# Two-buffered norms between phases, and a selective scan with part of its rows spread by DMA, a quarter of its input products on GpSimd and its convolution on TensorE

## The edit

A new `RowNorm` has two buffers for everything and a shift that lets ScalarE apply the norm (`xn = x * rdev - mean * rdev`). `between` is unrolled instead of looped, loads all eight groups of the node values ahead, adds beta on GpSimd, takes exponentials and logarithms of the softplus for all groups at the end, and computes the convolution on TensorE with four diagonal matrices. It also stores B and C to memory (`bc_dram`). In the scan the C rows of odd states and the B rows of each fourth state come from there by a DMA that reads one row into all 128 partitions; the product of each fourth state with u is GpSimd's; `hs` and `bu` have three buffers. The core of the diff:

```diff
+class RowNorm:                                  # stats, mean_var, var_eps, dev, rdev, shift: two of each
+    def shifts(self, nc, dve, j):
+        nc.vector.scalar_tensor_tensor(out=self.shift[j % 2][:, :], in0=self.mean_var[j % 2][:, :, 0], scalar=-1.0,
+                                       in1=self.rdev[j % 2][:, :], op0=ALU.mult, op1=ALU.mult
...
 def between(...)
   @block.tensor
+                def convolve(j):
+                    at = j // 2 * (S + D_CONV - 1) + j % 2 * HALF
+                    pe.wait_ge(u_out, j + 1)
+                    wait(pe, conv_out, j)
+                    for k in range(D_CONV):
+                        mm = nc.tensor.matmul(banks[:, conv_bank, :], diag[:, k, :], scan["u_flat"][:, at + k:at + k + HALF],
+                                              start=(k == 0), stop=(k == D_CONV - 1))
+                    mm.then_inc(conv_done, 1)
...
+                for j in range(NG):
                     if x_ln:
                         pe.wait_ge(x_normed, j + 1)
+                        wait(pe, xT_copied, j - 1)
...
+                    if add_node and j + 2 < NG:
+                        turn_node(j + 2)
                     if scan:
                         pe.wait_ge(xT_copied, j + 1)
+                        wait(pe, taken, j)
...
+                        if j > 0:
+                            convolve(j - 1)
   @block.vector
+                def add(j):
+                    node_ln.inverse(nc, dve, j)
...
+                    for t in range(4):
+                        op = nc.vector.scalar_tensor_tensor(
+                            out=scaled[at][:, t, :], in0=tiles(t), scalar=node_ln.mean_var[at][:, t, 0:1],
+                            in1=gb[:, 0, :], op0=ALU.subtract, op1=ALU.mult)
...
+                    dve.wait_ge(biased, j + 1)
+                    for t in range(4):
+                        row = xres[:, 4 * j + t, :]
+                        op = nc.vector.scalar_tensor_tensor(
+                            out=row, in0=scaled[at][:, t, :], scalar=node_ln.rdev[at][:, t:t + 1], in1=row,
+                            op0=ALU.mult, op1=ALU.add)
   @block.scalar
+                def normalise(j):
+                    act.wait_ge(x_ln.shift_ready, j + 1)
+                    wait(act, xT_done, j - 1)
+                    for t in range(4):
+                        op = nc.scalar.activation(xn[j % 2][:, t, :], xres[:, 4 * j + t, :], ACT.Identity,
+                                                  scale=x_ln.rdev[j % 2][:, t:t + 1], bias=x_ln.shift[j % 2][:, t:t + 1])
...
+                for j in range(NG):
+                    more = j + 1 < NG
+                    if add_node and more:
+                        node_ln.root(nc, act, j + 1)
+                    if x_ln:
+                        if not add_node and more:
+                            x_ln.root(nc, act, j + 1)
+                        normalise(j)
+                        if scan and j > 0:
+                            take(j - 1)         # Relu and Abs of delta, copies of u, B and C
+                        if scan and j > 1:
+                            take_conv(j - 2)
+                        if add_node and more:
+                            x_ln.root(nc, act, j + 1)
+                        copy_turned(j)
+                if scan:
...
+                    for b in range(B):
+                        nc.scalar.activation(mag[:, b, :], mag[:, b, :], ACT.Exp, scale=-1.0).then_inc(emag_ready, 1)
+                    for b in range(B):
+                        nc.scalar.activation(mag[:, b, :], mag[:, b, :], ACT.Ln, bias=ones[:, :]).then_inc(log_ready, 1)

 def selective_scan(...)
+        def on_pool(g):
+            return g % 4 == 3
+        def c_by_dma(g):
+            return g % 2 == 1
   @block.sync
+                def rows_of(g, first):
+                    b, n = g // N, g % N
+                    return scan["bc_dram"][first + n:first + n + 1, b * S:(b + 1) * S].to_broadcast([P, S])
+                def load_c(g):
+                    wait(sp, hc_ready, g - 3)
+                    sp.dma_start(c_dma[g // 2 % 2][:, :], rows_of(g, N)).then_inc(c_loaded[g // 2 % 2], 16)
+                for four in range(B * N // 4):
+                    wait(sp, pool_bu_ready, four - 1)
+                    sp.dma_start(b_dma[four % 2][:, :], rows_of(4 * four + 3, 0)).then_inc(b_loaded[four % 2], 16)
+                    load_c(4 * four + 1)
+                    load_c(4 * four + 3)
   @block.vector
-                    wait(dve, hc_ready, g - 1)
-                    nc.vector.tensor_tensor_scan(hs[g % 2][:, :], decay[g % 2], bu[g % 2][:, :], 0.0,
+                    wait(dve, hc_ready, g - 2)
+                    nc.vector.tensor_tensor_scan(hs[g % 3][:, :], decay[g % 2], bu[g % 3][:, :], 0.0,
   @block.gpsimd
+                def pool_bu(g):
+                    pool.wait_ge(b_loaded[g // 4 % 2], 16 * (g // 8 + 1))
+                    wait(pool, h_ready, g - 2)
+                    nc.gpsimd.tensor_tensor(bu[g % 3][:, :], b_dma[g // 4 % 2][:, :], u_of(g // N), ALU.mult
+                                            ).then_inc(pool_bu_ready, 1)
                 for g in range(B * N):
                     b, n = g // N, g % N
+                    if on_pool(g + 2):
+                        pool_bu(g + 2)
                     pool.wait_ge(h_ready, g + 1)
...
-                    if b < B - 1 and 6 <= n < 6 + CONV_STEPS:
-                        conv_step(b + 1, n - 6)
```

More of the change, by code:

```diff
@@ L1101, in between @@
         ph = Phase(nc, ctx, tag)
[L1102 to L1114, removed]
+        if add_node:
+            gb = ph.sb("gb", [P, 2, C])
+            nt = ph.sb("nt", [P, NG, HALF])
+            scaled = [ph.sb(f"scaled{k}", [P, 4, C]) for k in range(2)]
+            node_ln = RowNorm(ph, "node_ln", 1e-6)
+            loaded = [ph.sem(f"loaded{j}") for j in range(NG)]
+            turned, scaled_ready, biased, x_ready = (ph.sem(n) for n in ("turned", "scaled_ready", "biased", "x_ready"))
+        x_ln = RowNorm(ph, "x_ln", 1e-5) if to_nodes or scan else None
+        if x_ln:
+            xn = [ph.sb(f"xn{k}", [P, 4, C]) for k in range(2)]
+            xT = [ph.sb(f"xT{k}", [P, HALF]) for k in range(2)]
+            x_normed, xT_done, xT_copied = (ph.sem(n) for n in ("x_normed", "xT_done", "xT_copied"))
+        const = ph.sem("const")
+        stored = [ph.sem(f"stored{k}") for k in range(2)]
         if scan:
@@ L1140, in stack @@
[L1140 to L1152, removed]
+                    for j in range(NG):
+                        sp.dma_start(nt[:, j, :], nodes[NODES * B + j // 2][:, (j % 2) * HALF:(j % 2 + 1) * HALF]
+                                     ).then_inc(loaded[j], 16)
+                        if j == 0:
+                            sp.dma_start(gb[:, :, :], ln_gb).then_inc(const, 16)
+                            if scan:
+                                sp.dma_start(w_in[:, :], scan["w_in"]).then_inc(w_loaded, 16)
+                                sp.dma_start(scan["cols"][:, :], scan["cols_dram"]).then_inc(cols_loaded, 16)
@@ L1158, in group @@
[L1158 to L1174, removed]
+                        sp.wait_ge(x_ready, j + 1)
+                        sp.dma_start(out_dram.rearrange("(t p) d -> p t d", p=P)[:, 4 * j:4 * j + 4, :], x_rows(j)
+                                     ).then_inc(stored[j % 2], 16)
+                    if scan:
+                        sp.wait_ge(taken, j + 1)
+                        sp.dma_start(scan["bc_dram"][:, j * HALF:(j + 1) * HALF], bc[j % 2][:, :]
+                                     ).then_inc(bc_stored[j % 2], 16)
+                        sp.wait_ge(bc_split, j + 1)
+                        for k in range(3):
+                            sp.dma_start(scan["b_parts"][32 * k:32 * k + 32, j * HALF:(j + 1) * HALF],
+                                         bc_parts[j % 2][0:32, k, :]).then_inc(bc_stacked[j % 2], 16)
+                            sp.dma_start(scan["c_parts"][32 * k:32 * k + 32, j * HALF:(j + 1) * HALF],
+                                         bc_parts[j % 2][32:64, k, :]).then_inc(bc_stacked[j % 2], 16)
@@ L1176, in _ @@
+                for k in range(2):
+                    if to_nodes or out_dram is not None:
+                        sp.wait_ge(stored[k], 16 * (NG // 2))
+                    if scan:
+                        sp.wait_ge(bc_stacked[k], 96 * (NG // 2))
+                        sp.wait_ge(bc_stored[k], 16 * (NG // 2))
             @block.tensor
             def _(pe):
-                if scan:
[L1179 to L1186, removed]
@@ L1188, in group, with turn_node @@
-                def group(j, last=False):
-                    if add_node and not last:
-                        turn_node(j + 1)
+                def turn_node(j):
+                    pe.wait_ge(loaded[j], 16)
+                    wait(pe, scaled_ready, j - 1)
+                    for t in range(4):
```

(170 more changed lines are left out.)

252 lines of the change are left out of this document (118 added, 134 removed).

## The computation

```python
x = x + attn_a(layernorm(x), ...)          # x: 4 x 1024 x 128
x = x + ffn(layernorm(x), ...)             # six nodes of 8-head attention, then a layernorm
x = x + attn_b(layernorm(x), ...)          # the selective scan, below
x = x + ffn(layernorm(x), ...)

def attn_b(x, W_in, W_out, conv_w, conv_b, A_log, D_param):
    u, delta, BC = split(x @ W_in.T, 3)    # 128 columns each; of BC 32 are B and 32 are C
    u = depthwise_conv(u, conv_w, taps=4, causal) + conv_b
    delta = softplus(delta); A_T = -exp(A_log).T
    for t in range(1024):                  # h: batch x 128 channels x 32 states
        h = h * exp(delta[t] * A_T) + B[t] * u[t]
        y[t] = sum over states of h * C[t]
    return (y + u * D_param) @ W_out.T
```

## The kernel as it stood

| what | before |
|---|---|
| time, median of 3 runs | 6307.44 us (6303.2 to 6307.76) |
| the profiled execution: its own time, and the span of its profile | 6312.05 us, 6310.1 us |
| busy share PE, DVE, ACT, POOL | 90%, 83%, 69%, 23% |
| `enter_scan`: first norm statistics to the first DMA issue of the scan phase | 3308.7 to 3434.7 us |
| scan: first product with u to the end of the phase | 3445.5 to 3925.7 us |
| sum over states, 128x512 f32 on TensorE: each product is two instructions, 1.02 us for both from 3600 us on | x512, 264.6 us, mean 601 ns |
| load of node values, 512 KB (`ffn_xk`), issue to landing | 4.5 us |

### One profiled run, no edit

The page is one execution under the profiler, slowest core; times in us unless marked ns, Lnnn a source line. Parts: engine busy times, 40 slices in busy tenths (PEclk is TensorE's granted clock), DMA queues, the critical chain, the costliest instruction groups (busy, mean ns, idle before and its releaser), DMA issues. The chain is left out here.

```text
span 6310.1 us, 106443 instructions
## 1 busy us (share of the span) xinstructions
PE 5690.0 (90%) x40132; PEld 1743.5 (28%) x40132; DVE 5244.1 (83%) x8871; ACT 4382.2 (69%) x5129; POOL 1422.3 (23%) x1634
## 2 busy tenths in 40 slices
PE   4699994999999999999984787699999999999996
PEld 4122221222222222222221222122222222222221
DVE  4789875988888888888856999688888888888885
ACT  2377771777777777777764565377777777777774
POOL 0122111122122112212202875121222122122210
PEclk8799995999999999999996999799999999999997
DMA  3443322443344344344410000433443443344341
GB/s 126 66 74 64 55 45 59 87 88 63 84 91 71 73 91 90 62 82 91 72 39 21 0 1 7 88 64 80 90 75 71 90 91 64 81 90 80 68 78 48
DMA packets 260641, 435.35 MB, mean 69 GB/s; under 512 B 80304, under 2 KB 101936, under 8 KB 259120
## 3 DMA queue, kind: packets, MB, share of 16 engines
q1 hardware_dynamic: 260144, 428.70, 34.5%
HBM read 168.96 MB, written 47.86 MB: 34 GB/s over the span
## 5 line engine op out<-in xcount | busy, mean ns | idle before, releaser
L847 DVE TENSOR_REDUCE ffn_half_max<-banks 128x1 f32<-128x512 f32 x6144 | 3799.6, 681 | 583.1 <-PE banks L600 556.2
L721 ACT ACTIVATE ffn_probs<-banks 128x1024 f32<-128x1024 f32 x3072 | 2977.4, 1021 | 700.7 <-PE banks L617 679.1
L617 PE MATMUL banks<-ffn_q_stack,ffn_k_stack 64*128 64x512 bf16 (+1 forms) x12288 | 2435.0, 379 | 42.3 <-DMA ffn_q_stack<-ffn_max_rows 11.1
L600 PE MATMUL banks<-ffn_k_stack,ffn_q_stack 64*128 64x512 bf16 x6144 | 2155.9, 386 | 63.6 <-DMA ffn_q_stack<-ffn_q_parts 57.3
L627 PE MATMUL banks<-ffn_probs,ffn_v 128*32 128x512 f32 x12288 | 1635.6, 605 | 0.0
L617 PEld LDWEIGHTS banks<-ffn_q_stack,ffn_k_stack 64*128 64x128 bf16 (+1 forms) x12288 | 728.7, 94 | 1544.4 <-ACT ffn_probs L721 1048.7
L600 PEld LDWEIGHTS banks<-ffn_k_stack,ffn_q_stack 64*128 64x128 bf16 x6144 | 572.0, 94 | 933.5 <-DVE ffn_half_max L847 687.1
L847 DVE TENSOR_REDUCE first_half_max<-banks 128x1 f32<-128x512 f32 x1024 | 634.5, 682 | 93.7 <-PE banks L600 91.0
L824 POOL CAST ffn_max_parts<-ffn_negmax 128x16 bf16<-128x16 f32 x192 | 38.0, 198 | 2795.0 <-DVE ffn_negmax L852 2751.9
L721 ACT ACTIVATE first_probs<-banks 128x1024 f32<-128x1024 f32 x512 | 497.8, 1021 | 159.3 <-PE banks L617 157.0
L617 PE MATMUL banks<-first_q_stack,first_k_stack 64*128 64x512 bf16 (+1 forms) x2048 | 410.3, 387 | 34.9 <-DMA first_q_stack<-first_max_rows 24.9
(11 more groups left out here) (227 smaller groups left out, 3772.3 us busy)
## 6 DMA issues: line engine op xcount, KB each, us to landing
ffn_k_stack<-ffn_k_parts SPq DMA_DIRECT2D x576, 128.0 KB
ffn_q_stack<-ffn_q_parts SPq DMA_DIRECT2D x576, 128.0 KB, 9.5
ffn_xk<-node_values SPq DMA_DIRECT2D x48, 512.0 KB, 4.5
ffn_xq<-node_values SPq DMA_DIRECT2D x48, 512.0 KB, 5.7
ffn_xv<-node_values SPq DMA_DIRECT2D x48, 512.0 KB, 7.3
ffn_oT<-ffn_ctx_sb SPq DMA_DIRECT2D x768, 32.0 KB, 2.3
ffn_xr<-node_values SPq DMA_DIRECT2D x48, 512.0 KB, 4.2
ffn_rspread<-reciprocals SPq DMA_DIRECT2D x192, 128.0 KB
```

Source lines behind the costliest of these rows:

```text
L600: nc.tensor.matmul(a_bank(key), qs[pa][rows, 4 * b + pair, qb * P:(qb + 1) * P], ks[pa][rows, 4 * b + pair, half * HALF:(half + 1) * HALF] ...
L617: return nc.tensor.matmul(out[:, b, :], ks[p][rows, at, kb * P:(kb + 1) * P], qs[p][rows, at, (g % 2) * HALF:(g % 2 + 1) * HALF], start=ma ...
L721: nc.scalar.activation(probs[:, at:at + 2, :], b_banks(key), ACT.Exp).then_inc(s.b_taken, 1)
L847: nc.vector.tensor_reduce(half_max[:, g % 2, r % 2, (r % 8) // 2, b, r // 8:r // 8 + 1], a_bank(key), AX.X, ALU.max, negate=True).then_inc ...
```

## Timing with the edit

The edit saved 1.6% of the run time.

The kernel takes 6211.25 us (median of 3 runs, 6208.6 to 6213.33) where it took 6307.44 us. The ratio is 0.9844 with a 95% interval of 0.983 to 0.9857: 1.6% faster. The profiled execution took 6211.25 us, with a span of 6209.5 us.

The account below looks back on a forecast made before the run. VectorE was taken to set the scan's pace, with TensorE nearly always busy ahead of it. Gains of 37 + 20 + 3 + 18 + 8 + 3 = 89 us, less a few for GpSimd's thin margin, gave 6222 us, range 6196 to 6262.

Parts of the forecast that it names:

- Products moved from VectorE to GpSimd: In the scan: one product in four leaves VectorE, 32 x 1.15 us, about 37 us gained.
- GpSimd's lateness: In the scan: VectorE's waits for GpSimd, made late by convolution steps, go with the convolution; about 20 us gained.
- Start of the scan phase: Ahead of the scan's first state: the convolution chain is gone, 3 us gained.
- The phase ahead of the scan: Groups of 13.75 us fall to about 75 us for eight, less a new tail; 18 us gained.
- a new tail of 15 us: End of the phase ahead of the scan: exponentials and logarithms add some 15 us, taken off that phase's gain.
- the first, slow group: Ahead of the scan: TensorE's loop takes about 16 us at its slow pace, with the higher clock expected afterwards.
- TensorE's loop of 8.3 us: Ahead of the scan: projections, convolution, transposes and copy take about 8.3 us a group at the scan's 1.02 us product.
- VectorE, priced at some 7 us a group: Ahead of the scan: VectorE's work in a group falls to some 7 us.
- Last norms: In the last norms: a group goes from 5.65 us to 4.75, 8 us gained.
- Norms ahead of the two attentions: Ahead of both attention phases: still a chain ScalarE, TensorE and back of over 3 us; 3 us gain counted.
- The way to a slower kernel: Broadcast loads over 5.3 us each pace the scan at 510 us, TensorE's clock stays low: about 6340 us; slower 0.05.

## Looking back

### Why the prediction came out right, and where its terms were off

The main cause of the gain is the scan, 55.1 of the 100.6 us between the two profiled spans, and in it the products with u that left VectorE. VectorE sets the pace of the scan, busy 407 of 425 us, and a product costs it 1.20 us. With all products put back on VectorE, and the rest of the change left in, the scan took 39.0 us more and the kernel 6252.64 instead of 6211.25 us. The second cause is the phase ahead of the scan, 31.5 us.

- **Products moved from VectorE to GpSimd, forecast 37 us: 39.0 us.** Of these, 2.9 us are longer waits for the rows of B in the run without the move, so the products alone are worth about 36 us. GpSimd has room for its fifth product in four states: it still waits 44.7 us for VectorE's scans.
- **GpSimd's lateness, forecast about 20 us: the 20.6 us are gone, 16.0 us net.** With all products on VectorE and only two buffers of the scan's output VectorE waited for GpSimd nowhere, so the convolution between GpSimd's products had made it late; in the kernel before, all 15 of these waits lie in the three stretches where GpSimd works on it. With all products on VectorE about 5 us came back as waits for the B rows (1.9 us before, 6.9 us after). With the moved products in place such waits are 4.0 us, because half of the C rows come by DMA: with all C rows through TensorE and ScalarE they were 15.4 us and the scan 10.2 us longer. The prediction gave that DMA no worth of its own.
- **Start of the scan phase, forecast 3 us: 3.7 us.**
- **The phase ahead of the scan, forecast 18 us: 31.5 us; the step that was mis-sized.** The forecast took eight groups of 13.75 us before, 75 us after and a new tail of 15 us; that makes 20 us, and it wrote 18. The group's pace was forecast as 8.3 us and is 8.17. But the first, slow group was priced at 16 us with a convolution, and the first group has none: it took 8.6 us, and the higher clock was there behind it. And the new tail of some 15 us was counted in full. The exponentials and logarithms in it do take 13.3 us, but the kernel before had a tail as well: from the last group's transposes to the scan phase's first DMA issue it was 19.4 us and is now 26.6 us, so only 7.2 us are new. Seven groups gain 39.1 us, the tail takes 7.2 back, and the start of the phase 0.4.
- **What gives the 5.6 us a group.** About half, 2.9 us, is the exponential and logarithm with their table loads: with them taken in each group again, a group took 11.08 us and ScalarE was busy 9.88 of 10 us in the last ones. TensorE's clock was also lower in that run's two longest groups, 0.76 and 0.77 on average, so that the share of the 2.9 us that is ScalarE's work alone is not shown. Where the other 2.7 us come from stays open: the second buffers, the norm on ScalarE, beta on GpSimd and the fewer VectorE instructions were not tried apart. The trace of before shows three loads a group of 1.283 us; two of a group's instructions on ScalarE around one of them:

```profile
3405.44 0.60 ACT L1286 ACTIVATE enter_scan_mag<-banks 128x512 f32<-128x512 f32 x1 [2.07 <-PE banks L1201]
3406.05 1.28 ACT L1288 ACT_TABLE_LOAD   x1
3407.35 0.63 ACT L1288 ACTIVATE enter_scan_emag<-enter_scan_mag 128x512 f32<-128x512 f32 x1
```

  The Trainium skill, "ScalarE: Activation LUTs", section "What ACT_TABLE_LOAD costs", gives about 1283 ns for a load and a drain of some 1380 ns besides. The trace agrees with the load and shows no drain: the activation ahead ends at 3406.04 us, the load starts at 3406.05 and takes 1.28 us, and the exponential starts at 3407.35 us.
- **TensorE's loop of 8.3 us as what paces these groups was right in size and too simple.** In the last step, where VectorE is busy only 0.67 us, TensorE's loop takes 7.98 us by itself. But with three of the four taps left out, 2.65 us less for TensorE, a group fell only to 7.70 us on average: VectorE, priced at some 7 us a group, stands close behind, and TensorE's clock fell back in two stretches, to 0.83 and 0.81 on average. VectorE is that full in part because it waits beside GpSimd: about 4.0 of its 14.81 busy us in 16 us of the changed kernel are tiny instructions of the norms that take up to 2.39 instead of 0.17 us. The forecast had no such term; what the groups would take without it was not tried.
- **Last norms, forecast 8 us: 11.1 us.** A group takes 4.01 us, not 4.75: four VectorE instructions from PSUM take 1.13 us and four from SBUF 1.14 us. The forecast does not say how it came to 4.75, and its own two figures, 5.65 and 4.75, give 7.2 us for eight groups, not 8. The first groups lose some of the gain beside GpSimd: there the four instructions from SBUF took 4.09 us once.
- **Norms ahead of the two attentions, "I count 3 us": wrong in sign, 3.4 us were lost.** The prediction named the chain, ScalarE's norm, TensorE's transposes and ScalarE's copy, and then counted a gain all the same. The period is 3.43 us; before it was 3.41, with the norm on VectorE:

```profile
981.68 1.12 DVE L202 TENSOR_SCALAR enter_ffn_xn<-xres,enter_ffn_x_ln_mean_var,enter_ffn_x_ln_rdev 128x128 f32 x4
...
985.09 1.11 DVE L202 TENSOR_SCALAR enter_ffn_xn<-xres,enter_ffn_x_ln_mean_var,enter_ffn_x_ln_rdev 128x128 f32 x4
```

  Each phase is 1.7 us longer: the first norm starts 1.1 us later (3.20 instead of 2.06 us after the first statistics, behind a second group's statistics), and the last norm takes 1.64 us on ScalarE instead of 1.11 on VectorE. With the copy put one group later a group takes 2.11 us, each phase 9.6 us less, and the kernel 6189.75 us.
- **The way to a slower kernel, broadcast loads of over 5.3 us each that pace the scan at 510 us and a TensorE that stays at its low clock (6340 us), did not come.** The broadcast loads of one row landed in 3.7 and 4.9 us, not over 5.3, nothing waited for them, and the low clock lasted less than one group with a convolution.

The mechanisms of the scan were right. The total came within 11 us of the forecast because the 13.5 us missing in the phase ahead of the scan and the 6.4 us too much in the norms ahead of the attentions partly cancel; that is luck.

### What to carry to other kernels

Where one engine is full and another half idle, moving each n-th product can be worth its full time: here 39.0 us for 32 products of 1.20 us. The helper's input came by a path of its own, a DMA that spreads a row, free of the banks that the others share; the move without such a path was not tried, but the C rows alone, put back through the shared banks, cost 10.2 us. In the norms ahead of the attentions two buffers gained nothing, because ScalarE waited for its own group's round trip: look at the order of an engine's instructions first, and put the next group's work into the wait (9.6 us a phase here). When a tail is added, price it against the tail that was there. And when work goes to GpSimd, look at what VectorE's small instructions take beside it.

### What the runs showed of the hardware

A VectorE instruction on four numbers in each partition took 14 times its time while GpSimd worked on SBUF. The timeline of the changed kernel ahead of the scan:

```profile
3342.77 1.15 POOL L1424 TENSOR_TENSOR enter_scan_bc_parts<-enter_scan_bc_rest,enter_scan_bc_parts 64x512 bf16<-64x512 f32 x1
3342.78 2.39 DVE L1121 TENSOR_SCALAR ter_scan_node_ln_var_eps<-er_scan_node_ln_mean_var 128x4 f32<-128x4 f32 x1
3343.88 1.25 POOL L1409 TENSOR_TENSOR xres<-xres,enter_scan_gb 128x512 f32<-128x512 f32 x1
...
3345.20 0.20 ACT L1126 ACTIVATE enter_scan_node_ln_dev<-ter_scan_node_ln_var_eps 128x4 f32<-128x4 f32 x1 [3.37 <-DVE ter_scan_node_ln_var_eps L1121]
```

Undisturbed this instruction takes 0.17 us; here it ends as the second GpSimd instruction does, and ScalarE, which has waited 3.37 us, goes on only then. At the start of the scan phase a TENSOR_SCALAR of 128x32 takes 3.32 us beside a GpSimd cast of 3.59 us. In the last norms four instructions with both tensors in SBUF took 4.09 instead of 1.14 us, while GpSimd was busy without a break:

```profile
6175.59 4.09 DVE L1296 SCALAR_TENSOR_TENSOR xres<-leave_scaled,leave_node_ln_rdev,xres 128x128 f32<-128x128 f32 x4
```

VectorE's scans and products with one operand in PSUM keep their 2.28 and 1.20 us beside a GpSimd that is busy 372 of 425 us.

The Trainium skill, "SBUF — State Buffer", section "Who interferes with whom", says that VectorE and GpSimd share a port pair as an exclusive lock: VectorE instructions in a two-port mode contend with GpSimd, and so do those with two SBUF inputs while GpSimd reads SBUF, but not those with at most one SBUF input outside such a mode. The trace agrees, with 4.09 against 1.14 us for two SBUF inputs and 1.20 us unchanged for one; in which mode the instruction of 2.39 against 0.17 us ran, it does not show.

A broadcast DMA of one row of 4 KB to 128 partitions landed in about the time of an ordinary load of 512 KB (3.7 and 4.9 us against 4.5), three in each 12.9 us (412.8 us for 32 fours of states), at 122 GB/s in the page's slices of the scan.
